# A mixture-of-experts kernel with gated attention: gathers of expert outputs begin while the last expert pairs run, three row buffers, the attention batches written out, the last one by tiles

### What does this kernel compute?

```python
def attention(x, qkv, o_proj, gamma, beta):
    x_norm = (x - mean(x)) / sqrt(var(x) + 1e-5) * gamma + beta
    q, k, v = x_norm @ qkv[:, :256], x_norm @ qkv[:, 256:512], x_norm @ qkv[:, 512:]
    scores = where(causal, q @ k.T / sqrt(256), -inf)
    return softmax(scores) @ v @ o_proj + x

def ffn(x, gate_w, w1, w2, shared_gate_up, shared_down):
    probs = softmax(x @ gate_w.T)
    topk_w, topk_idx = top_k(probs, 6)
    topk_w = topk_w / sum(topk_w)
    combine = sum(one_hot(topk_idx, 64) * topk_w[..., None], axis=1)
    h = silu(einsum('th,eih->tei', x, w1))
    y = einsum('tei,ehi->teh', h, w2)
    g, u = split(x @ shared_gate_up.T, 2)
    return einsum('teh,te->th', y, combine) + silu(g) * u @ shared_down.T

xn = _layernorm(x)
out = x + attention(xn, ...) * silu(ffn(xn, ...))
```

### What does the change do?

- The gathers of y no longer wait for the last store. POOL issues the gathers of the two lowest experts of batch 0 when all pairs but the last two are stored, then the next two of batch 0, then the two lowest of batch 1, and the rest when all is stored. Each such early gather reads a view of `y_rows` that ends where the stored rows end.
- Three row buffers in place of two, with semaphores of their own for a first and a second part of a batch's gathers. The gathers read their indices from `y_row` and the combination its weights from `weight` directly; the copies to `yi_sb` and `wk_sb` are gone. The layout of `space_a` is reordered.
- `finish` handles two tiles in every two pairs, so it is over after half of the pairs; the second statistics move to pairs 16 to 23, four tiles at a time, and `rstd2_of` to the time before the gathers of the last eight experts.
- The eight batches are written out, without a loop. The combination is split 4, 4, 4 between the steps of the next batch, where it was 3, 3, 6, and each row waits for the row before the last one instead of the last one. Batch 6 is combined after the softmax's first steps of batch 7.
- The last batch is gathered, combined, gated and stored by tiles of 128 tokens; every store of the output is one tile.

```diff
-    LATE = 4
+    RING = 3
+    FIRST = [8, 4] + [K] * (NB - 2)
+    LAST = 2
+    REST = [2 * K - n for n in FIRST[:-1]] + [K - LAST]
     GROUPS, GT = 4, NT // 4
-    AHEAD = 6
...
-        y_sb = [room(0, 4 * H).rearrange("p (s i d) -> p s i d", i=2, s=2) for _ in range(2)]
         xg = [[room(0, 2 * H).rearrange("p (s d) -> p s d", s=2) for _ in range(2)] for _ in range(2)]
         th = [room(0, 2 * SLOTS) for _ in range(2)]
+        xg_t = [room(0, HC * SLOTS).rearrange("p (c s) -> p c s", c=HC) for _ in range(2)]
         hid = [[room(0, 2 * SLOTS) for _ in range(2)]]
-        xg_t = [room(0, HC * SLOTS).rearrange("p (c s) -> p c s", c=HC) for _ in range(2)]
+        y_sb = [room(0, 4 * H).rearrange("p (s i d) -> p s i d", i=2, s=2) for _ in range(2)]
         hid.append([room(0, 2 * SLOTS) for _ in range(2)])
 
 
+        def gathered(which):
+            return room(which, 2 * K * H).rearrange("p (s k d) -> p s k d", s=2, k=K)
+
         used[0] = 0
-        yg = [room(0, 2 * K * H).rearrange("p (s k d) -> p s k d", s=2, k=K) for _ in range(2)]
+        ring = [gathered(1), gathered(0)]
         z_sb = room(0, 2 * H).rearrange("p (s d) -> p s d", s=2)
         z_t = room(0, HC * S).rearrange("p (c s) -> p c s", c=HC)
         g_t = room(0, HC * S).rearrange("p (c s) -> p c s", c=HC)
+        room(0, 2 * SLOTS)
+        ring.append(gathered(0))
...
-        yi_sb = [sb(f"yi_sb{i}", [2, 8], U32) for i in range(2)]
-        wk_sb = sb("wk_sb", [2, 8])
+        yi_sb = sb("yi_sb", [8], U32)
+        wk_sb = sb("wk_sb", [8])
...
+                if eng is nc.gpsimd:
+                    eng.wait_ge(rounds_done, 1)
+                    eng.sem_inc(gathers_begun, 1)
...
-        def batches(body, eng):
-
-
-            body(0, 0, 0)
-            body(1, 1, 0)
-            with eng.Fori(1, NB // 2 - 1) as j:
-                body(2 * j, 0, j - 1)
-                body(2 * j + 1, 1, j)
-            body(NB - 2, 0, NB // 2 - 2)
-            body(NB - 1, 1, NB // 2 - 1)
+        def so_far(rows, b):
+
+            return sum(rows[b % RING:b + 1:RING])
...
-            with sp.Fori(0, NB // 2) as j:
-                for i in range(2):
-                    sp.wait_ge(out_ready[i], j + 1)
-                    sp.dma_start(out_tiles[:, bass.ds(2 * (2 * j + i), 2), :],
-                                 out_sb[i].rearrange("p (s d) -> p s d", s=2)).then_inc(out_stored[i], 16)
+            for b in range(NB):
+                for s in range(2):
+                    sp.wait_ge(out_ready, 2 * b + s + 1)
+                    sp.dma_start(out_tiles[:, 2 * b + s, :], out_sb[b % 2][:, s * H:(s + 1) * H]).then_inc(out_stored[b % 2], 16)
             for i in range(2):
-                sp.wait_ge(out_stored[i], 16 * (NB // 2 + 1))
+                sp.wait_ge(out_stored[i], 16 * NB)
...
+                        if e == E - 8:
+                            rstd2_of()
...
+            def rstd2_of():
+                pool.wait_ge(var2_ready, 1)
+                pool.tensor_scalar(var_eps[:], mean_var2[:, :, 1], EPS, None, ALU.add).then_inc(rstd2_step, 1)
+                pool.tensor_scalar(minus_mean[:], mean_var2[:, :, 0], -1.0, None, ALU.mult).then_inc(rstd2_step, 1)
+                pool.wait_ge(rstd2_step, 2)
+                pool.tensor_tensor(rstd2[:], var_eps[:], minus_half[:], ALU.pow).then_inc(rstd2_step, 1)
+                pool.wait_ge(rstd2_step, 3)
+                pool.tensor_tensor(shift2[:], minus_mean[:], rstd2[:], ALU.mult).then_inc(shift2_ready, 1)
+
+            def gather_y(b, s, k, landed, pairs=E // 2):
+                pool.indirect_dma_start(ring[b % RING][:, s, k, :], None, y_rows[0:pairs * 2 * SLOTS, :],
+                                        bass.IndirectOffsetOnAxis(ap=y_row[:, 2 * b + s, k:k + 1], axis=0)).then_inc(landed[b % RING], 16)
+
+            def gather_ks(b, ks, landed, pairs=E // 2):
+                for k in ks:
+                    for s in range(2):
+                        gather_y(b, s, k, landed, pairs)
+
             rounds(pool, experts, again)
 
-
-            pool.wait_ge(var2_ready, 1)
-            pool.tensor_scalar(var_eps[:], mean_var2[:, :, 1], EPS, None, ALU.add).then_inc(rstd2_step, 1)
-            pool.tensor_scalar(minus_mean[:], mean_var2[:, :, 0], -1.0, None, ALU.mult).then_inc(rstd2_step, 1)
-            pool.wait_ge(rstd2_step, 2)
-            pool.tensor_tensor(rstd2[:], var_eps[:], minus_half[:], ALU.pow).then_inc(rstd2_step, 1)
-            pool.wait_ge(rstd2_step, 3)
-            pool.tensor_tensor(shift2[:], minus_mean[:], rstd2[:], ALU.mult).then_inc(shift2_ready, 1)
-            pool.wait_ge(fin_done, 1)
-            pool.wait_ge(rounds_done, 1)
-
-            def two_batches(j):
-                for i in range(2):
-                    pool.wait_ge(yg_in[i], (2 * K - LATE) * 16 * j)
-                    pool.wait_ge(yg_late[i], LATE * 16 * j)
-                    pool.tensor_copy(yi_sb[i][:], y_row[:, bass.ds(2 * (2 * j + i), 2), :]).then_inc(yi_ready[i], 1)
-                    pool.wait_ge(yi_ready[i], j + 1)
-                    if not (isinstance(j, int) and j == 0):
-
-                        pool.wait_ge(routed_step, 2 * K * (2 * j + i - 2) + 2 * K - LATE + 1)
+            pool.wait_ge(fin_step, 6 * NT)
+            for c in range(2):
+                pool.wait_ge(y_stored[c], 16 * (E // 4 - 1))
+            pool.sem_inc(gathers_begun, 1)
+            gather_ks(0, range(0, 2), yg_first, E // 2 - 2)
+
+            pool.wait_ge(y_stored[0], 16 * (E // 4))
+            pool.sem_inc(gathers_begun, 1)
+            gather_ks(0, range(2, 4), yg_first, E // 2 - 1)
+
+            for i in range(2):
+                for c in range(2):
+                    pool.wait_ge(xg_t_done[c][i], E // 4)
+                pool.wait_ge(hid_ready[i], E // 2)
+            pool.sem_inc(gathers_begun, 1)
+            gather_ks(1, range(0, 2), yg_first, E // 2 - 2)
+
+            pool.wait_ge(y_stored[1], 16 * (E // 4))
+            pool.sem_inc(gathers_begun, 1)
+            gather_ks(0, range(4, K), yg_rest)
+            gather_ks(1, range(2, K), yg_rest)
+            for b in range(2, NB):
+                if b >= RING:
+                    pool.wait_ge(combined, b - RING + 1)
                     pool.sem_inc(gathers_begun, 1)
-                    for q in range(2 * K):
-                        if q == 2 * K - LATE:
-                            pool.wait_ge(combined[i], j)
-                            pool.sem_inc(gathers_begun, 1)
-                        k, s = q // 2, q % 2
-                        pool.indirect_dma_start(yg[i][:, s, k, :], None, y_rows,
-                                                bass.IndirectOffsetOnAxis(ap=yi_sb[i][:, s, k:k + 1], axis=0)
-                                                ).then_inc(yg_in[i] if q < 2 * K - LATE else yg_late[i], 16)
-
-            repeat(pool, 0, NB // 2, two_batches)
+                if b < NB - 1:
+                    gather_ks(b, range(0, K // 2), yg_first)
+                    gather_ks(b, range(K // 2, K), yg_rest)
+            for k in range(K):
+                gather_y(NB - 1, 0, k, yg_first)
+            for k in range(K):
+                gather_y(NB - 1, 1, k, yg_rest if k < K - LAST else yg_last)
...
+            def last_tanh(s):
+                act.wait_ge(combined, NB + s)
+                act.activation(ffn_th[:, s * H:(s + 1) * H], ffn[:, s, :], ACT.Tanh, scale=0.5).then_inc(ffn_th_ready, 1)
...
-                def four(t):
+                def four(t, finishing=()):
                     for u in range(2):
-                        if u:
-                            finish(r, t, 0)
+                        for v in finishing[u:u + 1]:
+                            finish(r, v, 0)
                         if not (isinstance(t, int) and t == NT - 1 and u == 1):
                             hidden(1 - u, n0 + 2 * t + u + 1)
                         y_evac(u, n0 + 2 * t + u, m0 + t)
-                    finish(r, t, 1)
+                        for v in finishing[u:u + 1]:
+                            finish(r, v, 1)
 
                 def statistics2(t):
 
-                    for u in range(2):
-                        ins = dve.bn_stats(stats2[:, bass.ds(2 * t + u, 1), :].rearrange("p o d -> p (o d)"),
-                                           xn_all[:, bass.ds(2 * t + u, 1), :].rearrange("p o d -> p (o d)"))
+                    for u in range(4):
+                        ins = dve.bn_stats(stats2[:, bass.ds(4 * t + u, 1), :].rearrange("p o d -> p (o d)"),
+                                           xn_all[:, bass.ds(4 * t + u, 1), :].rearrange("p o d -> p (o d)"))
                     ins.then_inc(stats2_step, 1)
 
+                repeat(dve, r, NT // 2, lambda t: four(t, (2 * t, 2 * t + 1)))
                 if isinstance(r, int):
-                    def four_and_statistics(t):
-                        four(t)
+                    with dve.Fori(0, NT // 4) as t:
+                        four(t + NT // 2)
```

(177 more changed lines are left out.)

18 lines of the change are left out of this document (7 added, 11 removed).

### Where does the old version spend its time?

One profiled execution on the slowest core, in us unless ns is written; L12 is line 12 of the kernel. 1 busy time (PEld: TensorE's weight loads), 2 busy tenths in 40 slices (PEclk: granted clock), 3 DMA queues, 4 the chain that ended last, 5 costly groups with the idle time before them and its releaser, 6 DMA issues.

```text
span 446.2 us, 7884 instructions
## 1 busy us (share of the span) xinstructions
PE 375.8 (84%) x2129; PEld 288.7 (65%) x2129; DVE 281.1 (63%) x932; ACT 152.6 (34%) x308; POOL 252.4 (57%) x289
## 2 busy tenths in 40 slices
PE   0995677999999999999999999967999999895120
PEld 0885565777776776776776777645888888684010
DVE  4689971466566665586565566641578968767625
ACT  2668542332332332331331332313534542341100
POOL 4432417755555555555556556027778777777771
PEclk9996998999999999999999999988999999999555
DMA  8561003588888888888878887323333333343331
GB/s 272 208 184 41 1 1 107 168 275 255 267 268 254 271 261 259 267 268 253 273 259 261 261 274 229 132 109 107 96 98 95 93 118 108 91 122 114 94 118 59
DMA packets 44535, 77.98 MB, mean 175 GB/s; under 512 B 6656, under 2 KB 32992, under 8 KB 44512
## 3 DMA queue, kind: packets, MB, share of 16 engines
q1 hardware_dynamic: 33056, 47.23, 32.4%
q0 software_dynamic: 10752, 29.37, 22.2%
q10 hardware_dynamic: 704, 1.12, 0.7%
HBM read 56.72 MB, written 20.97 MB: 174 GB/s over the span
## 4 chain that ended last, share of the span: by engine, by line
PE 61%; issue 13%; POOL 12%; DVE 9%; DMA 4%; ACT 1%; POOLq 0%; DVEq 0%; ACTq 0%
PE bank L1203 14%; PE bank L1218 12%; POOL space_a L519 10%; PE bank L1223 8%; PE bank L1192 7%; PE bank L1206 7%; PE bank L1138 3%; DMA space_a<-y_rows,yi_sb 2%; PE bank L1148 2%; DVE space_b L989 2%; PE bank L1117 2%; PE bank L1299 2%; DVE space_b L767 1%; DVE space_a L769 1%; PE bank L1308 1%
## 5 line engine op out<-in xcount | busy, mean ns | idle before, releaser
L449 POOL DMA_INDIRECT space_a<-xn_rows,slot_token x128 | 121.5, 949 | 99.9 <-PE bank L1192 53.1
L519 POOL DMA_INDIRECT space_a<-y_rows,yi_sb x96 | 104.2, 1086 | 33.9 <-issue 26.8
L598 ACT ACTIVATE space_a<-bank 128x512 f32<-128x512 f32 x64 | 34.7, 595 | 148.3 <-PE bank L1206 148.3
L822 DVE COPY space_a<-bank 128x512 f32<-128x512 f32 x64 | 41.2, 686 | 52.2 <-PE bank L1223 52.2
L1203 PE MATMUL bank<-space_a,w_sb 128*128 128x256 f32 x256 | 64.9, 397 | 0.0
L1218 PE MATMUL bank<-w_sb,space_a 128*128 128x256 f32 x256 | 60.7, 380 | 0.9 <-DVE space_a L822 0.9
L815 DVE SCALAR_TENSOR_TENSOR space_a<-space_a,bank 128x512 f32<-128x512 f32 x64 | 41.0, 681 | 31.6 <-ACT space_a L598 31.5
L1203 PEld LDWEIGHTS bank<-space_a,w_sb 128*128 128x128 f32 x256 | 47.1, 194 | 15.3 <-issue 9.9
L1218 PEld LDWEIGHTS bank<-w_sb,space_a 128*128 128x128 f32 x256 | 46.1, 190 | 6.6 <-issue 1.6
L989 DVE SCALAR_TENSOR_TENSOR space_b<-space_a,wk_sb,space_b 128x256 f32<-128x256 f32 x92 | 38.5, 477 | 15.7 <-DMA space_a<-y_rows,yi_sb 15.7
L1138 PE MATMUL bank<-xn_t,up_sb 128*128 128x256 f32 (+3 forms) x192 | 44.7, 382 | 0.0
(11 more groups left out here) (144 smaller groups left out, 483.6 us busy)
## 6 DMA issues: line engine op xcount, KB each, us to landing
y_rows<-space_a SPq DMA_DIRECT2D x32, 512.0 KB, 4.1
w_sb<-in_w_t SPq DMA_DIRECT2D x32, 352.0 KB, 4.4
w_sb<-in_w_main SPq DMA_DIRECT2D x32, 256.0 KB
w2r_sb<-in_w_rest SPq DMA_DIRECT2D x64, 48.0 KB
x_all<-in_x_rows SPq DMA_DIRECT2D x4, 512.0 KB, 9.3
xn_rows<-xn_all SPq DMA_DIRECT2D x4, 512.0 KB, 3.1
space_a<-xn_rows,slot_token POOLq DMA_INDIRECT x128
out_rows<-space_b SPq DMA_DIRECT2D x8, 256.0 KB, 2.3
```

The lines of the kernel that those rows point to most:

```text
L449: pool.indirect_dma_start(xg[c][i][:, h, :], None, xn_rows, bass.IndirectOffsetOnAxis(ap=index(h), axis=0)).then_inc(xg_in[c][i], 16)
L519: pool.indirect_dma_start(yg[i][:, s, k, :], None, y_rows, bass.IndirectOffsetOnAxis(ap=yi_sb[i][:, s, k:k + 1], axis=0)).then_inc(yg_in[i ...
L822: dve.tensor_copy(y_sb[c][:, :, i, :], bank[4 + i][:].rearrange("p (s d) -> p s d", s=2)).then_inc(y_ready[i], 1)
```

### How long did it take before?

| what | before |
|---|---|
| time, median of 3 runs | 447.65 us (446.49 to 447.78) |
| the profiled execution: its own time, its span | 448.21 us, 446.2 us |
| PE busy | 375.8 us, 84% of the span |
| DVE busy | 281.1 us, 63% |
| POOL busy | 252.4 us, 57% |
| ACT busy | 152.6 us, 34% |
| the chain that ended last, by engine | PE 61%, issue 13%, POOL 12%, DVE 9%, DMA 4% |

### What happened to the run time?

Run time went down by 3.1%.

| what | before | after |
|---|---|---|
| time, median of 4 runs | 447.71 us (446.49 to 447.89) | 433.36 us (433.12 to 433.76) |
| ratio, 95% interval | | 0.9686 (0.9667 to 0.9705) |
| span of the profiled execution | 446.2 us | 431.5 us |
| first gather of y, last gather of y | 298.8, 436.3 us | 290.2, 418.4 us |
| the 96 gathers in sum, the longest | 104.2, 3.23 us | 99.4, 1.60 us |

The kernel is 14.3 us faster; 16.2 were forecast, and 433.36 us lies in the range.

The account below looks back on a forecast made before the run. POOL's gathers of y were taken to set the end: twelve early ones end at 305, 84 more at 421.5, landing 3.1 later, then 6.9 less 1.1: span near 430.3, plus 1.4. Forecast 431.5 us, range 425 to 438.

Parts of the forecast that it names:

- POOL's line bounds the kernel before: Last third: POOL's 96 gathers of y rows set the pace, 137.5 us from the first at 298.8 to the last at 436.3.
- the first gathers move to about 289 us: Start of y gathers: pair 30's store is issued at 290.50 and takes 4.2 us, so pairs 28 and 29 land near 289.
- 305: End in us of the twelve early gathers, at 1.25 us each with about 1 us of waiting.
- waits for the previous combination: POOL's line before: with index copies, these make up the rest of 137.5 us beyond 96 times 1.39, which is 133.
- the pace of the other 84 gathers: POOL's gathers after the twelve early ones: 84 at 1.39 us each, ending at 421.5 us.
- what comes behind the last gather: End of the kernel: landing 3.1 us later, then 6.9 us less about 1.1, so the span ends near 430.3.
- the landing: Arrival of the last gather's rows, put 3.1 us after the gathers' end at 421.5 us.
- 6.9 us that lay behind the landing before: End of the kernel before: time from the last landing at 439.3 us to the span's end at 446.2.
- final work of half the width: Behind the last landing: final work at half width saves about 1.1 us of the 6.9 us.
- 1.4: Last term in us, added to the span's end near 430.3 to give the measured time.
- The second line: TensorE: five batches of 14.7 us after 330.7 end at 404.3; VectorE's about 20 us and the store end near 428.
- The risk named: First 16 pairs: routing delays TensorE over 1 us each and written-out batches stall on instruction loading: about 452 us; slower 0.03.

### Why was the prediction right in the time and wrong in the line that sets the end?

The change starts POOL's gathers of y rows before the last expert pairs are stored, gives them a third buffer, takes index copies out of them and writes the batches out; the kernel went from 447.71 to 433.36 us.

**The main cause.** POOL's line of 96 gathers became shorter and began earlier. Before, it set the end: the last began at 436.3 us, VectorE waited 23.3 us in all for gathered rows, and POOL's DRAIN that closes the program ended 8.4 us behind the end of the last gather, 0.2 us before the end of the span. After, the last began at 418.4 us, 17.9 us earlier: 8.5 us by the earlier start and 9.4 us by a shorter line, 128.1 us from first to last instead of 137.5. Of the shorter line 5.6 us are gaps between batches and 4.7 us gathers that take less time, less 0.9 us of waiting for a store.

Two halves were shown by runs. Writing POOL's gathers out, without the copies and without the waits for an earlier batch to land, gave 440.3 us in the kernel before with nothing else changed, 7.2 us less. The changed kernel with a late start took 440.5 us, with two buffers in place of three 440.5, with both undone 440.6: the other 7 us need the early start and the third buffer together. With two buffers POOL starts at 289.8 us, but then stands still for 10.3 us until batch 0 is combined; with a late start there is no lead to keep. The first half is not the gaps alone: with both undone and gaps of 1.0 us put back, by copies and semaphore increments, the changed kernel took 441.2 us, because its gathers summed to 96.7 us where the kernel before had 104.2.

**Right: POOL's line bounds the kernel before, and the first gathers move to about 289 us.** The first was at 290.2, the thirteenth at 306.2 us where the forecast had 305, and POOL never waited for VectorE. Before, it hardly did either: the forecast put part of its line down to waits for the previous combination, but its seven gaps over 0.35 us all hold an index copy, and in the kernel before with POOL's gathers alone written out no gap was over 0.35 us, though the waits for the combination were still in it.

**Nearly right: the pace of the other 84 gathers.** The forecast took 1.39 us each, with the mean of the kernel before; measured were 1.35 (306.2 to the end of the last at 419.6 us). It set the end of the last gather 1.9 us too late: it began the 84 gathers 1.2 us too early and gave them 3 us too much, because all 96 together fell from 104.2 to 99.4 us. That the index copies vanish was taken in by using this mean and leaving the gaps out; the gaps of 1.02 to 1.13 us in front of seven batches did fall to 0.30.

**Right in size by luck: what comes behind the last gather.** The forecast added 3.1 us for the landing, 6.9 us that lay behind the landing before, and took off 1.1 us for final work of half the width: 8.9 us behind the end of the last gather. But the 3.1 us count from a gather's start, not from its end, and no final work sets that time: POOL's DRAIN ends 8.42 us behind the end of the last gather in all ten kernels, and the span 0.2 us later where POOL is last. The landing counted behind the gather's end put in 1.3 us too much and the final work took off 1.1 that it does not give, so the errors nearly cancel. Added up as written (305, 84 times 1.39, 3.1, 6.9 less 1.1, and 1.4) the terms give 432.1 us and not 431.5.

**Wrong: that POOL's gathers set the end after, at 430.3 us, and TensorE's and VectorE's line comes second, at 428.** The second line set it, at 431.5 us; POOL's would have ended at 428.2. The second line was forecast to have its last scores at 404.3 us, and they came at 409.6, for two reasons.

The first batch's scores began 2.6 us later than before (305.4 against 302.7 us). Of these 0.6 were there before TensorE's first product of the pairs, 0.9 arose in the pairs, 0.5 in TensorE's pause behind them (3.25 us, not 2.76), 0.45 in its first four transposes (1.08 us, not 0.63), and 0.2 in the products after. The granted clock was 0.50 (1.2 GHz) over these transposes after the change and 1.00 (2.4 GHz) in the kernel before, where it fell only behind them; TensorE had paused for some 3 us in both, and why the clock differs is open.

And a batch takes TensorE 15.1 us, not 14.7, 2.4 us over six: with the combination split 4, 4, 4 the third part of the shared expert's hidden values (hs) comes behind eight additions instead of six. With the split put back to 3, 3, 6 a batch took 14.65 us, so this is shown. What follows the last scores took 21.9 us and not the 23.7 of the forecast, which gives 1.8 us back. The two lines were forecast 2 us apart, less than either could be sized to; the errors of the one (2.1 us too late) and of the other (3.5 us too early) decided the order. The time came out 1.9 us over the forecast, 1.2 of them in the span.

**What the second line costs.** POOL was done 3.26 us before the last store had landed. So 3.3 us of what POOL gained are hidden by VectorE, which takes 19.7 us from the last scores (409.6 us) to its last step, with the last store 1.9 us behind it. In the late-start kernel the last gather's end moved by 8.70 us and the span by 5.45, in the two-buffer kernel by 10.42 and 7.17: both less by 3.25.

**Why the split is nevertheless the better one.** With the combination split 3, 3, 6 and all else as changed the kernel took 435.3 us, not the 431 that TensorE's pace alone would give (an estimate: 433.4 less six times 0.4). Beside six additions without a pause one gather of each of seven batches took 2.3 to 3.3 us, and the gathers sum to 106.5 us instead of 99.4: POOL's DRAIN is the last again, at 433.1 us, with SP's behind the last store at 430.9. The trace shows a held gather ending 0.02 us behind VectorE's last operation in front of a pause (343.94 against 343.92 us). The page "SBUF — State Buffer" of the Trainium skill, section "Who interferes with whom", says that a VectorE instruction with two SBUF inputs contends with a GpSimd instruction that reads SBUF. The additions have two SBUF inputs, a gather reads its indices in SBUF, and the trace agrees; but not every gather under a run of additions is held: in the changed kernel one that began at 414.33 us, within twelve additions from 412.3 to 417.2, took 0.95 us.

**The last batch by tiles gave nothing that the runs show.** Gathered, combined and stored as a whole the kernel took 433.6 us (431.5 to 435.2) against 433.4. Where POOL's DRAIN comes last, still shorter final work cannot show: in the six such kernels with the last batch by tiles SP's, which comes when the last store has landed, ended 2.0 to 2.3 us before it.

**The risk named did not come.** It was that routing twice as dense would hold TensorE up by more than 1 us in each of the first 16 pairs. From TensorE's first product of the pairs to VectorE's last copy of y all 32 pairs took 0.9 us more (221.9 against 221.0); in the seven other kernels with the dense routing it was 0.5 to 1.2 us.

**Left open.** What POOL's DRAIN waits for in its last 8.4 us: the last bytes of the gathers' queue move 1.4 to 1.6 us behind the last gather's end in all ten traces, and nothing is on record for the 6.8 to 7.0 us that follow. The price of a gap on POOL: an increment behind each copy made gaps of 1.02 us out of 0.48, and the time was 441.2 against 440.3 us, ranges overlapping, because the gathers took 3.5 us less. And the denser routing, without which the routing's end would not be ready for the early gathers, was not undone by itself.

### What carries over to other kernels?

Look at what each engine does last, and not only at the chain of busy work: here a closing DRAIN on POOL, ending 8.4 us behind the last gather, set the end in eight kernels of ten. An early start is worth only as much as the buffers let it run ahead; undo each of the two alone before crediting either. When two lines are forecast 2 us apart, size both with their own starts, and look at what the change does to the order of work on the line that is now second. Long unbroken runs of two-input additions on VectorE went with longer gathers on POOL, and here splitting them was worth more than the wait of TensorE that it caused.

### What did the runs show of the hardware that was not expected?

- A gather on POOL that takes 0.95 us by itself takes up to 3.65 us beside VectorE; two held ones ended when VectorE paused (343.94 against 343.92 us, 345.58 against 345.56).
- POOL's closing DRAIN ends 8.41 or 8.42 us behind the end of its last gather in all ten kernels. Where it is the last, VectorE's last step ended 2.8 to 4.4 us before the end of the span and the last store was done before it.
- One semaphore increment between a copy and a gather on POOL widens the gap from 0.48 to 1.02 us; without it a copy of 128x16 adds 0.18 us to the 0.30 us that pass between any two gathers.
